# Routed layers 0 and 1: a table of tokens made by one-hot products and gathers by it, in place of scatters; ScalarE holds the weights in layer 1

**Profiler page.** One profiled execution on the slowest core, in us unless ns is written; L12 is line 12 of the kernel. 1 busy time (PEld: TensorE's weight loads), 2 busy tenths in 40 slices (PEclk: granted clock), 3 DMA queues, 4 the chain that ended last, 5 costly groups with the idle time before them and its releaser, 6 DMA issues. The chain is left out here.

```text
span 2827.3 us, 51940 instructions
## 1 busy us (share of the span) xinstructions
PE 2276.2 (81%) x17498; PEld 1590.6 (56%) x17498; DVE 1525.1 (54%) x4170; ACT 1462.9 (52%) x3656; POOL 1416.7 (50%) x2260
## 2 busy tenths in 40 slices
PE   6999999996285899994089949997896999965861
PEld 3666666664283566653089925664453677644740
DVE  3566666666114999996033337874001566541743
ACT  4666666664153999993012217876222476731321
POOL 2455455544406888852733367752001688636255
PEclk9999999998595999997599969999898999977975
DMA  4000000001222222202111134430001333111222
GB/s 148 1 1 1 1 1 1 1 1 34 84 62 80 82 71 76 74 25 94 52 46 50 42 89 118 116 107 8 7 0 31 106 99 95 45 59 59 84 60 64
DMA packets 100387, 153.91 MB, mean 54 GB/s; under 512 B 16722, under 2 KB 69860, under 8 KB 93092
## 3 DMA queue, kind: packets, MB, share of 16 engines
q1 hardware_dynamic: 88356, 128.84, 14.7%
q0 software_dynamic: 11776, 21.81, 2.7%
HBM read 100.37 MB, written 48.24 MB: 53 GB/s over the span
## 5 line engine op out<-in xcount | busy, mean ns | idle before, releaser
L181 POOL TENSOR_SCALAR A_prob<-A_prob,A_rinv 128x256 f32<-128x256 f32 x512 | 236.5, 482 | 342.9 <-DVE A_rinv L397 342.8
L993 DVE TENSOR_REDUCE A_nmax<-A_S 128x2 f32<-128x512 f32 (+1 forms) x512 | 312.1, 621 | 156.7 <-PE A_S L770 92.0
L922 ACT ACTIVATE A_PT<-A_E 128x512 f32<-128x512 f32 (+1 forms) x512 | 272.1, 549 | 123.4 <-PE A_E L788 48.0
L349 ACT ACTIVATE A_prob<-A_S,A_nmax 128x256 f32<-128x256 f32 x512 | 235.3, 478 | 4.9 <-DVE A_nmax L392 4.9
L1816 POOL DMA_INDIRECT sent<-x_state,row x160 | 154.7, 967 | 123.0 <-DVEq L2072 75.1
L392 DVE TENSOR_REDUCE A_nmax<-A_S 128x2 f32<-128x512 f32 x256 | 164.8, 685 | 94.1 <-PE A_S L268 94.1
L1823 POOL COPY L_wr<-L_w 128x1024 f32 (+1 forms) x144 | 104.4, 727 | 205.5 <-PE L_k L1897 124.7
L1588 DVE TENSOR_SCALAR_CACHE_REDUCE A_D<-A_S 128x256 f32<-128x256 f32 x512 | 193.4, 416 | 14.7 <-PE A_S L1371 14.5
L1594 DVE COPY A_PT<-A_T 128x512 f32<-128x512 f32 x256 | 174.7, 685 | 19.5 <-PE A_T L1384 19.3
L1384 PE MATMUL A_T<-ident_sb,A_D 128*128 128x128 f32 x1024 | 158.7, 278 | 28.3 <-ACT A_D L1513 15.1
L1990 ACT ACTIVATE L_silus<-L_k 128x512 f32<-128x512 f32 x72 | 43.0, 597 | 261.9 <-PE L_k L1893 261.9
(11 more groups left out here) (379 smaller groups left out, 6121.5 us busy)
## 6 DMA issues: line engine op xcount, KB each, us to landing
A_QS<-stack_q SPq DMA_DIRECT2D x144, 192.0 KB
A_KS<-stack_k SPq DMA_DIRECT2D x144, 192.0 KB
L_xe<-sent SPq DMA_DIRECT2D x46, 256.0 KB, 2.8
results<-L_ye SPq DMA_DIRECT2D x46, 256.0 KB, 2.0
stack_q<-A_parts SPq DMA_DIRECT2D x48, 192.0 KB
stack_k<-A_parts SPq DMA_DIRECT2D x48, 192.0 KB
L_w<-f_w SPq DMA_DIRECT2D x24, 256.0 KB, 10.2
sent<-A_zeros SPq DMA_DIRECT2D x9, 512.0 KB
```

The costliest lines, as they stand in the source:

```text
L181: nc.gpsimd.tensor_scalar(prob[:, n % NP, j, t, :], prob[:, n % NP, j, t, :], rinv[:, n % NP, j, t:t + 1], 1.0, ALU.mult, ALU.mult).then_i ...
L349: nc.scalar.activation(prob[:, n % NP, j, t, :], psS[n % 2][j][:, t, :], ACT.Exp, bias=nmax[:, n % NP, j, t:t + 1], scale=1.0, accum_out=r ...
L922: nc.scalar.activation(PT[:, n % RING, :], psE[n % 2][:, 0:BLOCKS, :].rearrange("p a b -> p (a b)"), ACT.Exp, scale=scale).then_inc(expd, 1)
L993: nc.vector.tensor_reduce(nmax[:, b % 2, :, h], view, AX.X, ALU.max, negate=True).then_inc(maxed, 1)
```

**Old kernel.**

| what | us |
|---|---|
| median of 3 runs | 2827.02 (2826.74 to 2828.44) |
| the profiled execution's own time | 2829.05 |
| its span in the profile | 2827.3 |
| TensorE, VectorE, ScalarE, GpSimd busy | 2276.2, 1525.1, 1462.9, 1416.7 |
| the 160 scatters of L1816 (layers 0, 1 and 3), busy | 154.7 |
| layer 0: the places are worked out; first transpose | 712.7; 758.75 |
| layer 0: last product ends; the next stage starts | 838; 842.3 |
| layer 1: the places are worked out; first transpose | 1334.5; 1421.56 |
| layer 1: last product ends; the next stage starts | 1626; 1629.8 |
| start to start of the same step of two tiles, layer 1 | 2.68 |

**Reference program.**

```python
# layer 0: one expert per token, at most 640 tokens per expert
expert_idx = jnp.argmax(probs, axis=-1)
mask = jax.nn.one_hot(expert_idx, num_experts)
ranks = jnp.cumsum(mask, axis=0) - 1.0
keep = (ranks < capacity) * mask
...
dispatch = jnp.einsum('tec,td->ecd', sec_mask, tokens)
h = jax.nn.relu(jnp.einsum('ecd,edh->ech', dispatch, w1) + b1[:, None, :])
expert_out = jnp.einsum('ech,ehd->ecd', h, w2) + b2[:, None, :]
ans = jnp.einsum('tec,ecd->td', combine_weights, expert_out)

# layer 1: the two best experts of each token, no limit
topk_p, topk_i = jax.lax.top_k(probs, TOP_K)
...
h = jax.nn.silu(xf @ gw.T) * (xf @ uw.T)
eo = h @ dw.T
out = out + mask[:, None] * eo * mean_w
```

**Patch.** In layers 0 and 1 (`tabular`) all tokens are first written in their own order to device memory (`rows`). VectorE splits each place into its tile and its row in the tile, and marks both as one-hot rows, the tile's multiplied by the token's number, in chunks of 8 blocks. TensorE multiplies the two, so that the sum in PSUM holds at [row, tile] the number of the token at that place. VectorE copies this table as integers to `index`, and GpSimd gathers each tile by one column of it straight into the buffer that TensorE transposes from. The scatters and the loads of sorted tiles fall away in these layers. A quad is now transposed before the third tile of the quad ahead of it and not before the first. In layer 1 the copies into the held weights move from GpSimd to ScalarE, two tiles ahead. Layer 3 is left as it was.

```diff
@@ -1662,6 +1663,8 @@
     G = 4
     NG = NT // G
     SEARCH = 31
+    tabular, CHUNK, HOLD_AHEAD = not cap2, 8, 2
+    TURN_AT = 2 if tabular else 0
     XE, HT, WR = 3, 3, 3
 
     with ExitStack() as ctx:
...
@@ -1716,9 +1719,13 @@
             veps, rstd, mhalf = sb("veps", [P, NT]), sb("rstd", [P, NT]), sb("mhalf", [P, NT])
         first_in, early = [], [(numbers[:], consts["numbers"].partition_broadcast(P))]
         late = [(w1[:, e, :], w["w1"][e]) for e in range(E)] + [(w2[:, e, :, :], w["w2"][e]) for e in range(E)]
+        if tabular:
+            token, index = sb("token", [P, NT]), sb("index", [P, Q], I32)
+            places, places_i = sb("places", [P, 2, K, NT]), sb("places_i", [P, 2, K, NT], I32)
+            at_row, at_tile = sb("at_row", [P, K, NT, P]), sb("at_tile", [P, K, NT, Q])
+            early += [(token[:], consts["token"])]
         if top1:
-            token, b1, b2 = sb("token", [P, NT]), sb("b1", [P, E, NF]), sb("b2", [P, E, P])
-            early += [(token[:], consts["token"])]
+            b1, b2 = sb("b1", [P, E, NF]), sb("b2", [P, E, P])
             late += [(b1[:], w["b1"]), (b2[:].rearrange("p e c -> p (e c)"), w["b2"].partition_broadcast(P))]
         if not top1:
             cnt, tiles, ends, begin = (sb(n, [P, E]) for n in ("cnt", "tiles", "ends", "begin"))
...
@@ -1749,6 +1756,8 @@
         chain, exps, placed, counted = sem("chain"), sem("exps"), sem("placed"), sem("counted")
         chosen, weighted_up = sem("chosen"), sem("weighted_up")
         tabled, sent_all = sem("tabled"), sem("sent_all")
+        x_kept, marked, index_psum, indexed = sem("x_kept"), sem("marked"), sem("index_psum"), sem("indexed")
+        X_LOADED = 16 * QUAD if tabular else 16
         x_loaded, stored = [sem(f"x_loaded{i}") for i in range(XE)], [sem(f"stored{i}") for i in range(2)]
         x_psum, xT_out, h_psum, u_psum, silu_out, h_out, d_psum, y_out = (
             sem("x_psum"), sem("xT_out"), sem("h_psum"), sem("u_psum"), sem("silu_out"), sem("h_out"), sem("d_psum"), sem("y_out"))
...
@@ -1780,6 +1789,8 @@
         with nc.Block() as block:
             @block.sync
             def _(sp):
+                if tabular:
+                    sp.dma_start(dram["rows"].rearrange("(t p) c -> p t c", p=P), x_state[:]).then_inc(x_kept, 16)
                 for dst, src in first_in:
                     sp.dma_start(dst, src).then_inc(biases_in, 16)
                 for dst, src in early:
...
@@ -1795,12 +1806,13 @@
                     sp.wait_ge(y_out, q + 1)
                     sp.dma_start(by_quad[1][q], ye[:, q % 2, :, :]).then_inc(stored[q % 2], 16)
 
-                sp.wait_ge(sent_all, 16 * K * NT)
-                for q in range(XE):
-                    load_x(q)
+                if not tabular:
+                    sp.wait_ge(sent_all, 16 * K * NT)
+                    for q in range(XE):
+                        load_x(q)
                 for q in range(NQ):
                     store_y(q)
-                    if q + XE < NQ:
+                    if not tabular and q + XE < NQ:
                         load_x(q + XE)
                 for i in range(2):
                     sp.wait_ge(stored[i], 16 * len(range(i, NQ, 2)))
...
@@ -1810,19 +1822,34 @@
                 if cap2:
                     nc.gpsimd.memset(mhalf[:], -0.5).then_inc(filled, 1)
                     pool.wait_ge(filled, 1)
+                def get_rows(i):
+
+                    q, k = divmod(i, QUAD)
+                    after(pool, x_psum, q - XE + 1)
+                    pool.indirect_dma_start(xe[:, q % XE, k, :], None, dram["rows"],
+                                            bass.IndirectOffsetOnAxis(ap=index[:, i:i + 1], axis=0)).then_inc(x_loaded[q % XE], 16)
+
+                def hold_weights(i):
+                    e = pool.value_load(expert[0:1, i:i + 1], min_val=0, max_val=E - 1)
+                    after(pool, h_psum, i - WR + 1)
+                    nc.gpsimd.tensor_copy(wr[:, i % WR, :], w1[:, bass.ds(e, 1), :].rearrange("p a f -> p (a f)")).then_inc(wr_out, 1)
+
+                if tabular:
+                    pool.wait_ge(x_kept, 16)
+                    pool.wait_ge(indexed, 1)
+                    for i in range(QUAD):
+                        get_rows(i)
+                    for i in range(QUAD, Q):
+                        get_rows(i)
+                    return
                 pool.wait_ge(placed, 1)
                 for t in range(NT):
                     for k in range(K):
                         pool.indirect_dma_start(sent, bass.IndirectOffsetOnAxis(ap=row[:, k, t:t + 1], axis=0), x_state[:, t, :], None).then_inc(sent_all, 16)
-                if not top1:
-                    pool.wait_ge(tabled, 1)
-                    pool.wait_ge(weights_in, LATE)
-                    for i in range(Q):
-                        e = pool.value_load(expert[0:1, i:i + 1], min_val=0, max_val=E - 1)
-                        after(pool, u_psum if mean2 else h_psum, i - WR + 1)
-                        nc.gpsimd.tensor_copy(wr[:, i % WR, :], w1[:, bass.ds(e, 1), :].rearrange("p a f -> p (a f)")).then_inc(wr_out, 1)
-                if not cap2:
-                    return
+                pool.wait_ge(tabled, 1)
+                pool.wait_ge(weights_in, LATE)
+                for i in range(Q):
+                    hold_weights(i)
                 for i in range(2):
                     pool.wait_ge(stored[i], 16 * len(range(i, NQ, 2)))
 
...
@@ -1850,6 +1877,18 @@
                         pe.wait_ge(weighted_up, 1)
                         nc.tensor.matmul(flat(psN), consts["ones"][:], flat(val), start=True, stop=True).then_inc(counted, 1)
 
+                def count_tokens():
+
+                    n = 0
+                    for c in range(NT // CHUNK):
+                        for k in range(K):
+                            n += 1
+                            pe.wait_ge(marked, 3 * n)
+                            for t in range(CHUNK * c, CHUNK * (c + 1)):
+                                i = nc.tensor.matmul(bank[7][:, 0:Q], at_row[:, k, t, :], at_tile[:, k, t, :], start=(k == 0 and t == 0),
+                                                     stop=(k == K - 1 and t == NT - 1))
+                    i.then_inc(index_psum, 1)
+
                 def turn_biases():
                     pe.wait_ge(hot, 1)
                     for f in range(NF):
...
@@ -1870,7 +1909,7 @@
                     i.then_inc(sy_psum, 1)
 
                 def turn(q):
-                    pe.wait_ge(x_loaded[q % XE], 16 * (q // XE + 1))
+                    pe.wait_ge(x_loaded[q % XE], X_LOADED * (q // XE + 1))
                     after(pe, xT_out, q - 1)
                     for k in range(QUAD):
                         i = nc.tensor.transpose(psX[q % 2][:, k * P:(k + 1) * P], xe[:, q % XE, k, :], consts["ident"][:])
...
@@ -1936,6 +1975,8 @@
                         i.then_inc(b2_psum, 1)
 
                 count()
+                if tabular:
+                    count_tokens()
                 if cap2:
                     pe.wait_ge(loaded, EARLY)
                     shared_up(0)
...
@@ -1953,7 +1994,7 @@
                 turn(0)
                 before = None
                 for i in range(Q):
-                    if i % QUAD == 0 and i // QUAD + 1 < NQ:
+                    if i % QUAD == TURN_AT and i // QUAD + 1 < NQ:
                         turn(i // QUAD + 1)
                     e = expert_of(i)
                     up(i, e)
...
@@ -1982,12 +2023,23 @@
                             after(act, sy_psum, c - 1)
                             nc.scalar.activation(sT[:, c % 2, f, :], psHs[f][:], ACT.Gelu, bias=sb1[:, f:f + 1]).then_inc(sh_out, 1)
                     act.wait_ge(b1t_out, 1)
+                def hold_weights(i):
+                    e = act.value_load(expert[0:1, i:i + 1], min_val=0, max_val=E - 1)
+                    after(act, u_psum, i - WR + 1)
+                    nc.scalar.activation(wr[:, i % WR, :], w1[:, bass.ds(e, 1), :].rearrange("p a f -> p (a f)"), ACT.Copy).then_inc(wr_out, 1)
+
                 act.wait_ge(weights_in, LATE)
+                if mean2:
+                    act.wait_ge(tabled, 1)
+                    for i in range(HOLD_AHEAD):
+                        hold_weights(i)
                 for i in range(Q):
                     act.wait_ge(h_psum, i + 1)
                     if mean2:
                         after(act, h_out, i - 1)
                         nc.scalar.activation(silus[:, i % 2, :], psG[i % 2][:], ACT.Silu).then_inc(silu_out, 1)
+                        if i + HOLD_AHEAD < Q:
+                            hold_weights(i + HOLD_AHEAD)
                         continue
                     after(act, d_psum, i - HT + 1)
                     for f in range(NF):
...
@@ -2070,6 +2122,30 @@
                     link(nc.vector.tensor_scalar(row[:], lin[:], -(QUAD * P), None, ALU.bitwise_and))
```

(27 more changed lines are left out.)

**Estimate beforehand.** Where the change acts, GpSimd alone was taken to bound the kernel. Taking its scatters off the path saves 23.5 us in layer 0 and 53 in layer 1: 2827 minus 76.5 is 2750.5, predicted as 2751 us, range 2739 to 2767.

**Outcome.** The edit saved 2.3% of the run time.

Measured beside the kernel before, the changed kernel took 2766.88 us (2761.68 to 2770.63, 8 runs) against 2830.68 (2826.74 to 2835.53, 8 runs): a ratio of 0.9774, interval 0.9762 to 0.9785, or 63.8 us less. The profiled execution has a span of 2764.0 us against 2827.3.

| stage | before, us | after, us | difference |
|---|---|---|---|
| up to layer 0's routed part | 698.1 | 697.8 | -0.3 |
| routed part of layer 0 | 144.2 | 126.7 | -17.6 |
| of it, up to the first transpose | 60.7 | 41.8 | -18.8 |
| attention 1 | 473.2 | 477.1 | +4.0 |
| routed part of layer 1 | 314.4 | 266.6 | -47.8 |

What follows compares the result with a forecast made beforehand.

Steps and rivals of the forecast that it cites:

- attention 1: Attention stage between the routed parts of layers 0 and 1: counted with the rest as untouched, so no change in time.
- the chain of scatters on GpSimd: Layers 0 and 1: 32 and 64 scatters, one each 1.27 us in layer 0, alone hold TensorE back before its first transpose.
- small tables late: Start of the routed parts: the copy of all tokens delays the small tables about 2 us in layer 0, hardly in layer 1.
- splitting the places: Ahead of the first transpose in layers 0 and 1: splitting the places adds 0.75 us to each.
- VectorE's marks: VectorE marking the places: four chunks of 2.35 us, 9.4 in layer 0; eight of 2.85, 22.9 in layer 1.
- products left after the last mark: Table in layers 0 and 1: TensorE's last products at the low clock add 2.5 us to each.
- copy of the table, hand-overs: Behind the table's products in layers 0 and 1: the copy of the table and hand-overs add 0.6 us to each.
- four gathers: GpSimd ahead of the first transpose in layers 0 and 1: four gathers at 1.27 us, 5.1 us in each.
- landing: Ahead of the first transpose in layers 0 and 1: landing, listed after the four gathers, adds 2.2 us to each.
- ScalarE's copies: Layer 1 tiles: a copy of about 1.1 us beside a 0.60 us activation, 1.7 of TensorE's 2.68, is hidden.
- the strongest way to slower: ScalarE's run-time-address copy lengthens each of 72 tiles by over 1.1 us, giving back 80, ending near 2832; slower overall 0.03.

**Why the prediction was right, and where it was 12.7 us off.**

**The main cause was named rightly: the chain of scatters on GpSimd.** The prediction said that the scatters alone held TensorE back. In layer 0 the first transpose now comes 18.8 us sooner and the stage is 17.6 us shorter; in layer 1 it is 48.4 and 47.8 us. With the table in layer 1 alone the kernel took 2781.4 us beside 2826.6 for the kernel before, and layer 0 was back at 144.5 us. With all of the change but the table it took 2830.5 beside 2826.6, and neither layer gained. The sum of the two stages, 65.4 us, less 4.0 lost in attention 1 and plus 1.9 gained in stages that did not change, is the 63.3 by which the profiled span fell.

**The time was 2767 us and not 2751; against the kernel before 63.8 us were gained, not 76.5.** The range, 2739 to 2767, held the time only at its upper edge: 2766.88, in a run-to-run spread of 2761.7 to 2770.6. That it lies inside is luck; the mechanism was right, and a sixth of the forecast gain did not come. Of the shortfall of 13.2 us by the profiled spans (63.3 for 76.5), 9.3 came ahead of the first transposes of the two layers, 1.9 behind them, 4.0 in attention 1, and 1.9 went the other way in unchanged stages. The terms ahead of the first transposes, from the stage's start or from the moment when the places are worked out, in us:

| term | layer 0 predicted, measured | layer 1 predicted, measured |
|---|---|---|
| small tables late | 2.0, 2.6 | 0, 0 |
| splitting the places | 0.75, 0.7 | 0.75, 0.8 |
| VectorE's marks | 9.4, 7.9 | 22.9, 19.9 |
| products left after the last mark | 2.5, 8.2 | 2.5, 10.4 |
| copy of the table, hand-overs | 0.6, 1.1 | 0.6, 1.0 |
| four gathers | 5.1, 5.0 | 5.1, 4.9 |
| landing | 2.2, 1.9 | 2.2, 1.8 |
| sum | 22.5, 27.3 | 34, 38.7 |

**The step that failed is the term for the table's last products, put at 2.5 us a layer.** It took the table to be limited by VectorE, with only the last chunk's products left over. In float32 a product is two passes, each 0.216 to 0.217 us at the granted clock of 0.50, so 0.43 us a product: 13.9 us for 32 and 27.6 us for 64, more than the marks need (7.9 and 19.9). TensorE is the slower of the two, and what is left after the last mark is 8.2 and 10.4 us, 13.5 more than the two terms said. With both one-hot arrays in bfloat16 (and only the low seven bits of the token's number) that wait fell to 0.5 and 0.8 us and the kernel took 2749.7 us beside 2826.6: VectorE's marks were then the limit. That this time is the one forecast for the change is in part chance: the marks were cheaper than forecast, and attention 1 was longer by 3.6 us. The trace before held the warning, in a row of layer 0 behind the first transposes, at a granted clock of 0.50:

```profile
760.72 3.78 PE L1893 MATMUL L_k<-L_xT,L_w 128*128 128x128 f32 x16
```

These are two tiles with four products of 128x128 float32 each, eight products in 16 records, and the next products start 3.57 us behind them, 0.22 us a record. By that row alone the table's 64 records need about 14 us in layer 0, an estimate, against the 9.4 forecast for the marks. The prediction doesn't say how it came to 2.5; it is less than the 3.5 us of one chunk's eight products in two passes each, and more than the 1.7 of eight single ones.

**A smaller error went the other way.** The marks were priced at 2.35 and 2.85 us a chunk of eight blocks and took 1.94 and 2.47. The single operations were priced well (1.25 for 128x1024, measured 1.22), but in a run of operations without waits between them each starts about 0.08 us before the row of the last one ends, so the durations don't add up. It made the marks 4.6 us shorter in all, but brought nothing: VectorE was not the limit, and the wait for the products grew by as much. Net of that the wrong term cost 9 us.

**ScalarE's copies were hidden, as predicted.** They took 1.06 us at an address read at run time, behind an activation of 0.60, in 2.68 us a tile, and the strongest way to slower that the prediction named, a copy that lengthens each of 72 tiles by over 1.1 us, did not come about: from first transpose to end of stage, layer 1 took 208.9 us against 208.3. With the copies back on GpSimd, between the gathers, the stage took 266.7 us against 266.6, so who makes the copies does not matter here.

**What the prediction left out: attention 1, which it called untouched, grew by 4.0 us.** The two windows, each about 80 to 90 us into that stage, are of the kernel before, then of the changed one (the number ahead of the last two is the granted clock):

```profile
922.00:932.00 10.00, 8.38 (x56) 6.15 (x58) 8.22 (x34) 8.83 (x13) 9.35 (x10) 0.85 0.40 110
```

```profile
904.40:914.40 10.00, 8.91 (x41) 6.94 (x40) 7.42 (x30) 7.54 (x9) 9.33 (x12) 0.50 0.43 119
```

TensorE's clock rises later in the filling of that stage. By about 135 us into it the changed kernel is 3.7 us behind; from there on both keep one pace, 24.8 us from one group of loads to the next. Three profiles without the table in layer 1 (the kernel before twice, and all of the change but the table) have 473.2, 474.2 and 472.6 us, with a granted clock of 0.86, 0.86 and 0.88 in the ten microseconds from 80 us in; five with it have 476.0 to 477.1 us and 0.50 to 0.57, among them the kernel that left layer 0 as before, with 476.1. So it is hardly the spread between executions, and it is not layer 0's part. That the later clock costs these microseconds was not shown: in the kernel with the copies on GpSimd it was 1.00 from 90 us in, as before the change, and the stage still took 476.0. Why something that comes later in the program goes with it stays open: some 3 us that no run here explains.

**What to carry to other kernels.**

Before a chain on one engine is replaced by a pipeline over two, price both sides in the records that the profile shows, and at the clock of that stretch: a float32 product here was two records, each about 0.217 us at the low clock with 40 columns as with 72, and that, not the marks of 1,024 elements a partition, set the new length. When a serial producer is taken off the path, the price of each new stage matters only where it is the slowest; moving the copies of the weights to an engine with room was worth nothing by itself.

**What the runs showed of the hardware that was not expected.**

- A float32 product did not get cheaper with fewer moving columns here: 0.217 us a pass with 40 of them (13.88 us for 64 records) and 0.216 with 72 (27.58 for 128), both at the granted clock of 0.50. In bfloat16, at the same clock, the weight loads of eight products took 0.33 us with 40 columns and 0.49 with 72, or 0.041 and 0.061 each: there the cost grew with the columns.
- TensorE was busy for 27.6 us on end and its granted clock was 0.50 all the time. Where idle products had first brought it to 1.00, it fell while the table's products of layer 0 ran, without a pause in between: 1.00 over the first 30 records, 0.58 over the rest. A busy TensorE is not by itself one at full clock.
